# Layer two of a two-layer kernel: its second product as seven integer block products per pair of row blocks, and its first weights loaded during the last tile of layer one

## The chip, the cores and the metric

The kernel runs on the eight cores of one Trainium2 chip. Each core takes one of eight sequences (4096 rows of 1024 numbers) and all cores run the same program; nothing is exchanged. The time is the device time of the slowest core, in microseconds (us). Three runs of the kernel before gave a median of 2000.1 us (1999.34 to 2007.12).

## The reference, cut to what matters

```python
# layer 1: x = x + attn_like(layernorm(x)): a recurrence over time and a gated product (silu(z w1) * (z w3)) w2
# layer 2:
def act_quant(x):      # one scale per row
    scale = 127.0 / clip(max(abs(x), axis=-1), 1e-05)
    return clip(round(x * scale), -128, 127) / scale
def weight_quant(w):   # one scale for all of w, values -1, 0, 1
    scale = 1.0 / clip(mean(abs(w)), 1e-05)
    return clip(round(w * scale), -1, 1) / scale
def bitlinear(x, w, b):
    return einsum('bsd,fd->bsf', act_quant(rmsnorm(x)), weight_quant(w)) + b
h = gelu(bitlinear(layernorm(x), w1, b1))     # 1024 -> 4096, the "first product"
x = x + bitlinear(h, w2, b2)                  # 4096 -> 1024, the "second product"
```

Both operands of the second product are small integers: the rows are whole numbers from -127 to 127 and the weights are -1, 0 or 1. So sums and differences of blocks of them are exact in 16 bits (rows) and in 8 bits (weights).

## The kernel before, in words

The program has five instruction streams (TensorE, VectorE, ScalarE, GpSimd, SyncE), each written out by hand in its own function (`pe_prog`, `dve_prog`, `act_prog`, `pool_prog`, `sync_prog`). There is no scheduler. Every stream runs in the order of its code and waits for semaphores of the others.

Layer one works on 16 tiles of 256 rows. A tile is 22 slices of the gate and value products (`gate_val(t, fs)`, psG, L845), followed by the down product (`down`, psO, L857). Work for the neighbouring tiles stands between the slices: statistics, the recurrence, turning blocks (L866). Layer two's weights are read and reduced to -1, 0, 1 in 128 pieces of 128x512 during tiles 6 to 15: VectorE compares a piece with two thresholds (`tern`, L1147 and L1152), GpSimd stores it to DRAM as 8-bit numbers (L490) and loads the next (L485). The rows of a finished tile are quantised (`quant`, L1124 and L1134) and stored to DRAM (`store_xq`). The buffer R that they leave from is then written again by ScalarE for the next tile (`u`, L631), and TensorE turns that (`turn_u`, L866).

Layer two works on 32 blocks of 128 rows. `up(i)` is the first product of block i, in 8 groups of 8 matmuls of 512 columns. Four PSUM banks are free for them, so the group after next but two waits for VectorE's `pre` (L1311). `pre` scales and adds the bias, ScalarE takes gelu and the sum of squares (L769, L776), VectorE the largest number (`hmax`, L1320). GpSimd's `chain(i)` makes the block's scale out of five one-column instructions (L586 to L598). VectorE quantises (`quant_h`, L1325 and L1330) and transposes in 32x32 squares (L1232); SyncE's 16 small DMAs (`move_h`) finish the transposition into HQT. `dn(i)` is the second product, 64 matmuls (L995), and `final` reads it out of PSUM (L1372) onto the residual XO, to which `skip_b` (L1363) has added b2. The rows xqh are loaded from DRAM, transposed (`squares_x`) and moved in the same way into XQT.

TensorE's order in layer two is up(0), up(1), and then up(i+2), dn(i) for every i. All of layer two's buffers lie over layer one's, so the loads of its weights wait: `f1q` until the last gate product has been done (GpSimd, L567), `f2q` until the last weight has been stored.

## Time and profile before

| | |
|---|---|
| median of three runs | 2000.1 us (1999.34 to 2007.12) |
| profiled execution, span of the slowest core (core 1) | 2002.2 us |
| spans of the eight cores | 1986.1 to 2002.2 us |
| granted TensorE clock, mean over the span, dies 0 and 1 | 0.993 and 0.989 of full |
| TensorE busy with matmuls | 1915.6 us (96%) |
| VectorE, ScalarE, GpSimd busy | 65%, 37%, 23% |
| chain of work that ended last | TensorE 76%, DMA 8%, VectorE 5%, issue 4% |

The own time of the profiled execution is known by its span alone, from the first to the last instruction of the slowest core: 2002.2 us, 2.1 us above the median of the runs. A matmul's busy time in this profile is longer than the step from one matmul to the next, since they are pipelined; the steps are read from start times. Times within the execution count from the start of the span. The last gate product ends at about 1080 us; what follows is layer two with the end of layer one's last tile.

### The profile page before, as it was taken

The numbers are of one execution on the slowest core, as the hardware profiler recorded it, in microseconds if no ns is written. First come the engines' busy times: TensorE is split into PE (matmuls) and PEld (weight loads), VectorE is DVE, ScalarE is ACT, GpSimd is POOL, SyncE is SP. The second block draws the span as 40 slices with busy tenths as digits, with TensorE's granted clock in tenths as the row PEclk, the third lists the DMA queues.
The fourth block names the chain that finished last, engine by engine and source line by source line (L and its number), as shares of the span: only waits on it lengthen the run. The fifth ranks groups of instructions, "written<-read, shape, count | busy, mean of one in ns | idle before, by whom it ended". The sixth has DMA issues, their size and how long they took to land.

```text
span 2002.2 us, 36852 instructions; the slowest of 8 cores (1986.1 to 2002.2 us)
## 1 busy us (share of the span) xinstructions
PE 1915.6 (96%) x11906; PEld 1141.3 (57%) x11906; DVE 1307.3 (65%) x1950; ACT 733.9 (37%) x1590; POOL 465.6 (23%) x931
## 2 busy tenths in 40 slices
PE   3898999999999999999999799999999999999999
PEld 2665776678766776677765344444444444444444
DVE  4416555456777777777875877676666766676763
ACT  3113665663222322232321534443334433344431
POOL 2002212113443444344445111101111111111010
PEclk8899999999999999999999999999999999999999
DMA  9942566552433243324336744444444444444432
GB/s 199 170 80 86 164 182 191 157 170 91 120 120 98 80 127 113 109 78 131 119 101 189 212 96 105 105 105 80 98 95 101 103 91 89 96 99 103 93 72 76
DMA packets 411966, 234.97 MB, mean 117 GB/s; under 512 B 354304, under 2 KB 355328, under 8 KB 410368
## 3 DMA queue, kind: packets, MB, share of 16 engines
q1 hardware_dynamic: 375872, 135.35, 26.9%
q0 software_dynamic: 17472, 63.72, 13.3%
q10 hardware_dynamic: 18432, 33.56, 6.0%
q8 instruction: 96, 1.57, 0.3%
q14 instruction: 94, 0.77, 0.1%
HBM read 157.82 MB, written 50.33 MB: 104 GB/s over the span
## 4 chain that ended last, share of the span: by engine, by line
PE 76%; DMA 8%; DVE 5%; issue 4%; POOL 3%; SPq 2%; ACT 2%; DVEq 0%; ACTq 0%; POOLq 0%
PE psO L995 22%; PE psG L845 20%; PE psG L980 15%; PE psO L857 8%; PE psBU L980 5%; DMA w<-w13T 2%; SPq L291 2%; PE psO L814 1%; PE psBU L796 1%; DMA f1h<-TO 1%; DMA B2T<-b 1%; PE psO L899 1%; DMA f2h<-TO 1%; DMA TQ<-f2T 1%; DVE X L1099 1%
## 5 line engine op out<-in xcount | busy, mean ns | idle before, releaser
L845 PE MATMUL psG<-ZT,w 128*128 128x256 bf16 x5376 | 617.2, 275 | 29.1 <-DVE GV L1091 17.7
L845 PEld LDWEIGHTS psG<-ZT,w 128*128 128x128 bf16 x5376 | 524.8, 99 | 114.0 <-issue 43.9
L995 PE MATMUL psO<-f2q,HQT 128*128 128x512 fp8e4 x2048 | 447.9, 380 | 0.0
L980 PE MATMUL psG<-f1q,X 128*128 128x512 fp8e4 x1536 | 342.1, 379 | 3.7 <-DVE PRE L1311 3.6
L995 PEld LDWEIGHTS psO<-f2q,HQT 128*128 128x128 bf16 x2048 | 200.9, 98 | 242.5 <-issue 1.9
L769 ACT ACTIVATE H<-PRE 128x512 f16<-128x512 f32 x256 | 160.9, 629 | 463.4 <-DVE PRE L1311 459.1
L857 PE MATMUL psO<-w2sb,GV 128*128 128x512 bf16 x1256 | 285.4, 380 | 0.0
L657 ACT ACTIVATE GS<-psG 128x256 bf16<-128x256 f32 x352 | 133.3, 381 | 413.0 <-PE psG L845 406.4
L980 PEld LDWEIGHTS psG<-f1q,X 128*128 128x128 bf16 x1536 | 149.6, 98 | 186.2 <-issue 6.7
L1091 DVE TENSOR_TENSOR GV<-GS,psG 128x256 bf16<-128x256 bf16 x336 | 140.1, 417 | 169.4 <-ACT GS L657 164.8
L857 PEld LDWEIGHTS psO<-w2sb,GV 128*128 128x128 bf16 x1256 | 119.6, 98 | 160.1 <-issue 32.0
L1311 DVE SCALAR_TENSOR_TENSOR PRE<-psG,SC,B1T 128x512 f32<-128x512 f32 x192 | 142.4, 743 | 90.7 <-PE psG L980 85.7
L1320 DVE TENSOR_REDUCE MX<-H 128x1 f32<-128x512 f16 x256 | 173.1, 676 | 10.9 <-ACT H L769 10.8
L776 ACT ACTIVATE SQJ<-H 128x512 bf16<-128x512 f16 x256 | 161.3, 630 | 40.9 <-ACT H L769 8.8
L586 POOL TENSOR_SCALAR R<-MR 128x1 f32<-128x1 f32 x32 | 29.6, 924 | 476.5 <-DVE MR L1359 476.5
L1152 DVE SCALAR_TENSOR_TENSOR TO<-TQ,SM,TM 128x512 fp8e4<-128x512 f32 x128 | 96.3, 753 | 61.1 <-DMA f1h<-TO 25.6
L980 PE MATMUL psBU<-f1q,X 128*128 128x512 fp8e4 x512 | 121.6, 381 | 7.1 <-DVE PRE L1311 7.1
L678 ACT ACTIVATE TQ<-TQ 128x512 f32<-128x512 f32 x128 | 79.6, 625 | 37.4 <-DMA TQ<-f1T 23.0
L1372 DVE SCALAR_TENSOR_TENSOR XO<-psO,IV,XO 128x512 f32<-128x512 f32 x64 | 46.7, 731 | 68.2 <-PE psO L995 68.2
L1325 DVE TENSOR_SCALAR H<-H,G 128x4096 f16<-128x4096 f16 x32 | 41.2, 1286 | 75.2 <-POOL G L598 75.2
L980 PEld LDWEIGHTS psBU<-f1q,X 128*128 128x128 bf16 x512 | 50.0, 98 | 68.4 <-issue 8.7
L445 POOL TENSOR_SCALAR SM<-SM 128x1 f32<-128x1 f32 x32 | 36.4, 1139 | 190.1 <-ACT R L648 190.0
(108 smaller groups left out, 1659.4 us busy)
## 6 DMA issues: line engine op xcount, KB each, us to landing
HQT<-HB SPq DMA_DIRECT2D x512, 64.0 KB, 2.1
X<-x SPq DMA_DIRECT2D x32, 512.0 KB, 4.7
xoh<-X SPq DMA_DIRECT2D x32, 512.0 KB, 4.5
TQ<-f1T ACTq DMA_DIRECT2D x64, 256.0 KB, 3.7
TQ<-f2T ACTq DMA_DIRECT2D x64, 256.0 KB, 3.4
TQ<-f1T POOLq DMA_DIRECT2D x64, 256.0 KB, 3.8
TQ<-f2T POOLq DMA_DIRECT2D x64, 256.0 KB, 3.9
XO<-xoh SPq DMA_DIRECT2D x32, 512.0 KB, 3.4
```

The costliest lines, as they stand in the source:

```text
L657: e.activation(out=GS[n % 3][0:fsz, :], in_=psG[n % 3][0:fsz, 0:TT], func=AF.Silu).then_inc(a_si, 1)
L678: e.activation(out=TQ[i % NTQ][:], in_=TQ[i % NTQ][:], func=AF.Abs, accum_out=SUMS[:, i:i + 1]).then_inc(a_abs, 1)
L769: e.activation(out=H[i % 2][:, g * 512:(g + 1) * 512], in_=PRE[n % 3][:], func=AF.Gelu).then_inc(a_h, 1)
L776: e.activation(out=SQJ[:], in_=H[i % 2][:, g * 512:(g + 1) * 512], func=AF.Square, accum_out=MS8[:, g:g + 1]).then_inc(a_hsq, 1)
L845: mm = e.matmul(psG[n % 3][0:fsz, k * TT:(k + 1) * TT], w13[:, at:at + fsz], ZT[:, c, :], start=(c == 0), stop=(c == NC - 1))
L857: mm = e.matmul(psO[b][:, h * 512:(h + 1) * 512], gvs(t, fs)[:, b * 128:(b + 1) * 128], w2sb[0:fsz, fs, h * 512:(h + 1) * 512], start=(fs ...
L980: mm = e.matmul(PS6[n % 4][:], XQT[i % 2][:, c // 2, :, c % 2], f1q[:, c, g * 512:(g + 1) * 512], start=(c == 0), stop=(c == NC - 1))
L995: mm = e.matmul(PS7[i % 2][h], HQT[i % 3][:, fc // 2, :, fc % 2], f2q[:, fc, h * 512:(h + 1) * 512], start=(fc == 0), stop=(fc == F2 // 12 ...
L1091: e.tensor_tensor(out=gvs(t, fs), in0=GS[n % 3][0:fsz, :], in1=val, op=ALU.mult).then_inc(v_gv, 1)
L1152: e.scalar_tensor_tensor(out=TO[i % 2][:], in0=w[:], scalar=TH[:, 1, wi:wi + 1], in1=TM[:], op0=ALU.is_lt, op1=ALU.subtract, reverse1=True ...
L1311: e.scalar_tensor_tensor(out=PRE[n % 3][:], in0=PS6[n % 4][:], scalar=SC[i % 2][:], in1=B1T[:, g * 512:(g + 1) * 512], op0=ALU.mult, op1=A ...
L1320: e.tensor_reduce(out=MX8[:, g:g + 1], in_=H[i % 2][:, g * 512:(g + 1) * 512], axis=AX.X, op=ALU.max, apply_absolute_value=True).then_inc( ...
```

## The change

Two blocks of rows form a pair, a 2 by 2 matrix A of blocks (two row blocks, and the 4096 inner elements in two halves). The second weights are a 2 by 2 matrix B (two inner halves, two halves of 512 columns). Instead of eight block products (2 x 64 matmuls) the pair takes seven (7 x 16 matmuls), on sums of blocks. The sums of B (T1 to T4) are made once, in layer one, and stored in 8 bits. The sums of A (S1 to S4) are made for each pair by four instructions of VectorE on 2048 16-bit numbers. They are worked through in the order A11, S1, S2, A12, S3, S4, A22 (the first operand's name stands for the product). S1 and S2 are summed behind groups 3 and 5 of the pair's second `first`, S3 and S4 behind its end. The products pile up in three PSUM banks, and VectorE adds a bank onto XO at each of its stages (`take`), seven times per pair instead of four.

What else moves:

- TensorE's order: up(0), up(1), the last tile's `down`, and then up(2p), up(2p+1) and the seven products of the pair before.
- The weights' pieces are rounded (multiply, add, min, max) instead of compared, and ScalarE makes the 8-bit numbers (`tern_out`, two slices after VectorE; GpSimd stores after three). A group of four pieces of the second weights also makes its four sums.
- The rows of layer one's output are transposed in 32x32 squares in `quant`, and stored by four DMAs in pieces of 64 numbers instead of one DMA; they are loaded by four DMAs straight into XA. `squares_x` and its 16 small DMAs are gone.
- f1q and b1 are loaded by SyncE within the last tile, from its slice 5 on. f2q is loaded by GpSimd in seven parts of four DMAs: four after the last gate product, three after the last `down`.
- `skip_b` goes from VectorE to GpSimd; PRE has four buffers instead of three, XO and IV four.

```diff
@@ constants
+DN_ORDER = (0, 4, 5, 1, 6, 2, 3)
+    BANK = {0: 0, 5: 0, 6: 0, 3: 0, 4: 1, 2: 1, 1: 2}
@@ pe_prog
-        def dn(i):
-            if i < 2:
-                q.wait_ge(v_ev, 2 * (NT - 1) + i + 1)
+        def product(p, P):
+            n = DN_AT[P]
...
+            if P == S2:
+                q.wait_ge(v_dn, 7 * p + DN_AT[A11] + 1)
+            if P == S3:
+                q.wait_ge(v_dn, 7 * p + DN_AT[S2] + 1)
+            if P == S4:
+                q.wait_ge(v_dn, 7 * p + DN_AT[S1] + 1)
+            if P == A22:
+                q.wait_ge(v_dn, 7 * p + DN_AT[S3] + 1)
...
+            for ch in range(16):
+                mm = e.matmul(psD[BANK[P]], stationary(p, P, ch), f2q[n][:, ch, :],
+                              start=(ch == 0 and P in (A11, S1, A12)),
...
         for i in range(2):
             up(i)
-        for i in range(NB):
-            if i + 2 < NB:
-                up(i + 2)
-            dn(i)
+        for b in range(2):
+            for h in range(2):
+                down(NT - 1, b, h)
+        for p in range(1, NB // 2 + 1):
+            for i in range(2 * p, min(2 * p + 2, NB)):
+                up(i)
+            for P in DN_ORDER:
+                product(p - 1, P)
@@ dve_prog
+            e.tensor_scalar(out=R[b][:].bitcast(FP16), in0=Tb[b][:], scalar1=-MAGIC, scalar2=None,
+                            op0=ALU.add).then_inc(v_qr, 1)
+            q.wait_ge(v_qr, k + 1)
+            squares(R[b][:], v_q)
...
+        def sums(p, P):
...
+            e.tensor_tensor(out=flat(operand(p, P)), in0=flat(operand(p, a)),
+                            in1=flat(operand(p, b)), op=op).then_inc(v_ss, 1)
...
+        def take(p, P):
...
+            q.wait_ge(p_dn, 7 * p + n + 1)
...
+            e.scalar_tensor_tensor(out=x, in0=psD[BANK[P]], scalar=IV[i % 4][:], in1=x,
+                                   op0=ALU.mult, op1=ALU.add).then_inc(v_dn, 1)
...
+        for p in range(1, NB // 2 + 1):
+            i = 2 * p
+            if i < NB:
+                first(i)
+                first(i + 1)
...
+            sums(p - 1, S3)
+            sums(p - 1, S4)
+            take(p - 1, A11)
+            if i < NB:
+                quant_h(i)
+            for P in (S1, S2, A12):
+                take(p - 1, P)
+            if i < NB:
+                quant_h(i + 1)
+            for P in (S3, S4, A22):
+                take(p - 1, P)
@@ pool_prog
+        q.wait_ge(p_o, NB)
+        for n in range(4, 7):
+            load_f2(n)
+        for b in range(2):
+            stats_e(NT - 1, b)
+            if b:
+                scale_in(2)
+            scale_e(NT - 1, b)
+        for p in range(1, NB // 2 + 1):
...
+            skip_b(i - 2)
+            skip_b(i - 1)
+            if i < NB:
+                scale_in(i + 1)
+                chain(i)
+                chain(i + 1)
@@ sync_prog
+                q.wait_ge(p_val, NG * t + 5)
+                e.dma_start(out=B1T[:], in_=brow(b1d, F2)).then_inc(d_b1, 16)
+                for g in range(8):
+                    q.wait_ge(p_val, NG * t + (5 if g == 0 else 9 if g < 5 else 13))
...
+                    for k in range(4):
+                        e.dma_start(out=f1q[32 * k:32 * (k + 1), g].rearrange(
```

TensorE, middle of layer two, before. psG and psBU are the four banks of the first product, HQT the quantised rows, psO the banks of the second product:

```order
L980 MATMUL psG<-f1q,X 128x512 x24
L980 MATMUL psBU<-f1q,X 128x512 x8
L980 MATMUL psG<-f1q,X 128x512 x24
L980 MATMUL psBU<-f1q,X 128x512 x8
L995 MATMUL psO<-f2q,HQT 128x512 x64
```

The same place now, with buffer numbers. AB holds a pair's four blocks, SS three of the four sums (the fourth lies in AB01), f2q0 to f2q6 the seven weight blocks:

```order
L1121 MATMUL psBU<-f1q,XA0 128x512 x8
L1149 MATMUL psO0<-f2q0,AB00 128x512 x16
L1149 MATMUL psO0<-f2q1,SS0 128x512 x16
L1149 MATMUL psO0<-f2q2,SS1 128x512 x16
L1149 MATMUL psO1<-f2q3,AB00 128x512 x16
L1149 MATMUL psO0<-f2q4,SS2 128x512 x16
L1149 MATMUL psO0<-f2q5,AB01 128x512 x16
L1149 MATMUL psO0<-f2q6,AB01 128x512 x16
L1121 MATMUL psG0<-f1q,XA1 128x512 x8
```

Sixteen matmuls per pair are gone; two first products (128 matmuls) stand in a row, and then all of the pair's second product (112).

VectorE, from the end of a first product to the next `pre`, before:

```order
L1358 TENSOR_REDUCE MR<-MX 128x1
L1359 TENSOR_REDUCE MR<-MS 128x1
L1363 TENSOR_TENSOR XO<-XO,B2T 128x1024
L1325 TENSOR_SCALAR H<-H,G 128x4096
L1330 TENSOR_SCALAR HQ<-H 128x4096
L1232 STREAM_TRANSPOSE HB<-HQ 128x2048
L1372 SCALAR_TENSOR_TENSOR XO<-psO,IV,XO 128x512 x2
L1311 SCALAR_TENSOR_TENSOR PRE<-psG,SC,B1T 128x512 x2
```

And now, from the end of the pair's two first products:

```order
L1494 TENSOR_REDUCE MR<-MX 128x1
L1495 TENSOR_REDUCE MR<-MS 128x1
L1522 TENSOR_TENSOR SS<-AB 128x2048
L1522 TENSOR_TENSOR AB<-AB,SS 128x2048
L1537 SCALAR_TENSOR_TENSOR XO<-psO,IV,XO 128x512
L1500 TENSOR_SCALAR H<-H,G 128x4096
L1503 TENSOR_SCALAR H<-H 128x4096
L1305 STREAM_TRANSPOSE H<-H 128x2048
L1537 SCALAR_TENSOR_TENSOR XO<-psO,IV,XO 128x512 x3
```

Behind the last of these rows the three rows of the quantisation (L1500, L1503, L1305) and the L1537 x3 come once more. Both quantisations of the pair and all seven `take`s now stand beside the seven products.

GpSimd at the end of layer one, now. f2q4 to f2q6 are the last three parts of the second weights, SM the small statistics of the last tile's output:

```order
L681 TENSOR_SCALAR IV1<-MR,SW 128x1
L692 DMA f2q4<-f2h 32x8x1024 x4
L692 DMA f2q5<-f2h 32x8x1024 x4
L692 DMA f2q6<-f2h 32x8x1024 x4
L514 TENSOR_SCALAR SM<-SM 128x1
L516 TENSOR_SCALAR SM<-SM 128x1
L519 TENSOR_TENSOR SM<-SM,NEGH 128x1
L528 TENSOR_SCALAR SM<-SM 128x1
```

Before, the statistics of the last tile stood behind the sixteen loads of f1q (L567), which began at the last gate product; now they stand behind twelve loads that wait for the last `down`.

## Rows read from the trace of the kernel before

**Rows 1.** Busy time by engine, steady layer two; TensorE, its loads, VectorE, ScalarE, GpSimd.

```profile
1458.20:1513.40 55.20, 55.20 (x257) 25.02 (x256) 37.76 (x51) 21.60 (x48) 6.46 (x14) 1.00 0.44 96
```

**Rows 2.** Chain that ended last: start, length, what.

```profile
1403.94 13.81 PE psO L995 x64
...
1956.47 41.45 PE psO L995 x192
```

**Rows 3.** Timeline of TensorE, end of layer one and start of layer two.

```profile
1080.26 19.89 PE L857 MATMUL psO<-w2sb,GV 128*128 128x512 bf16 x88
1100.08 5.36 PE L980 MATMUL psG<-f1q,X 128*128 128x512 fp8e4 x24
...
1154.11 15.00 PE L995 MATMUL psO<-f2q,HQT 128*128 128x512 fp8e4 x64
```

**Rows 4.** Groups of instructions by form, 1250 to 1900 us: busy us, mean ns, idle before.

```profile
L1320 DVE TENSOR_REDUCE MX<-H 128x1 f32<-128x512 f16 x189 | 127.7, 676 | 5.6 <-ACT H L769 5.6
...
L1311 DVE SCALAR_TENSOR_TENSOR PRE<-psG,SC,B1T 128x512 f32<-128x512 f32 x144 | 107.1, 743 | 71.4 <-PE psG L980 71.4
...
L1232 DVE STREAM_TRANSPOSE HB<-HQ 128x2048 f32<-128x2048 f32 x23 | 53.2, 2311 | 4.0 <-DVE HQ L1330 4.0
...
L1372 DVE SCALAR_TENSOR_TENSOR XO<-psO,IV,XO 128x512 f32<-128x512 f32 x48 | 35.0, 730 | 37.9 <-PE psO L995 37.9
L1325 DVE TENSOR_SCALAR H<-H,G 128x4096 f16<-128x4096 f16 x23 | 29.6, 1287 | 57.5 <-POOL G L598 57.5
L1330 DVE TENSOR_SCALAR HQ<-H 128x4096 bf16<-128x4096 f16 x23 | 28.2, 1226 | 4.0 <-DVE H L1325 4.0
```

**Rows 5.** Timeline of VectorE behind the first product that ends at 1403.94.

```profile
1406.65 0.15 DVE L1359 TENSOR_REDUCE MR<-MS 128x1 f32<-128x8 f32 x1
1406.72 1.22 DVE L1363 TENSOR_TENSOR XO<-XO,B2T 128x1024 f32<-128x1024 f32 x1
```

**Rows 6.** One tile's instructions (MR), 1250 to 1900 us: ns least/median/most.

```profile
L586 POOL TENSOR_SCALAR R<-MR x23: 190/1028/1057, 1268.8 to 1876.9; 128x1 f32<-128x1 f32 x23
```

**Rows 7.** Groups of instructions by form, layer one, 600 to 1000 us.

```profile
L1152 DVE SCALAR_TENSOR_TENSOR TO<-TQ,SM,TM 128x512 fp8e4<-128x512 f32 x79 | 59.5, 753 | 37.4 <-DMA f1h<-TO 17.3 <-DVE TM L1147 10.6 <-DMA f2h<-TO 9.5
L1091 DVE TENSOR_TENSOR GV<-GS,psG 128x256 bf16<-128x256 bf16 x132 | 54.9, 416 | 32.6 <-ACT GS L657 31.7 <-issue 0.2
...
L1099 DVE TENSOR_TENSOR X<-X,psO 128x1024 f32<-128x1024 f32 x12 | 14.6, 1217 | 0.2
```

**Rows 8.** DMA issues over the whole span: count, size of one, median us to landing.

```profile
HQT<-HB SPq DMA_DIRECT2D x512, 64.0 KB, 2.1
...
xqh<-R SPq DMA_DIRECT2D x32, 256.0 KB, 3.7
```

**Rows 9.** Timeline of SyncE's queue: one block's 16 small moves.

```profile
1415.77 10.45 SPq L291 DMA_DIRECT2D HQT<-HB  x16
```

**Rows 10.** Timeline of GpSimd, end of layer one.

```profile
1081.11 11.87 POOL L567 DMA_DIRECT2D f1q<-f1h  x16 [2.79 <-PE psG L838]
```

**Rows 11.** Timeline of VectorE, the last tile's output.

```profile
1093.19 0.21 DVE L1111 BATCH_NORM_AGGREGATE SM<-SM 128x2 f32<-128x12 f32 x1
...
1100.31 0.69 DVE L1134 TENSOR_SCALAR R<-T 128x1024 bf16<-128x1024 f32 x1 [0.17 <-DVE T L1124]
1100.92 1.21 DVE L1099 TENSOR_TENSOR X<-X,psO 128x1024 f32<-128x1024 f32 x1
...
1103.69 0.21 DVE L1111 BATCH_NORM_AGGREGATE SM<-SM 128x2 f32<-128x12 f32 x1
```

**Rows 12.** Timeline of VectorE in tile 12: the end of quantising a block.

```profile
863.54 0.69 DVE L1134 TENSOR_SCALAR R<-T 128x1024 bf16<-128x1024 f32 x1 [0.17 <-DVE T L1124]
```

**Rows 13.** Timeline of ScalarE in tile 12: R written anew.

```profile
868.37 1.24 ACT L631 ACTIVATE R<-X,SM 128x1024 bf16<-128x1024 f32 x1 [1.21 <-POOL SM L436]
```

**Rows 14.** Timeline of TensorE in tile 12: R turned.

```profile
870.09 0.61 PE L866 MATMUL psO<-IDB,R 128*128 128x128 bf16 x8
```

**Rows 15.** Who waited for whom, 200 to 1080 us: us in total, times, longest.

```profile
PE psG L845 <- DVE GV L1091: 17.7, 20, 2.6
```

More of the change, by code:

```diff
@@ L30 @@
 PIECES = [(0, c * 128, j * 512) for c in range(8) for j in range(8)]
-PIECES += [(1, c * 128, j * 512) for c in range(32) for j in range(2)]
+PIECES += [(1, k * 1024 + h * 512 + m * 128, j * 512) for k in range(4) for m in range(4)
+           for h, j in ((0, 0), (0, 1), (1, 1), (1, 0))]
 NPC = len(PIECES)
+NF1P = 64
+A11, A12, S4, A22, S1, S2, S3 = range(7)
+B11, B21, B22, T4, T1, T2, T3 = range(7)
+DN_ORDER = (0, 4, 5, 1, 6, 2, 3)
+DN_AT = {P: n for n, P in enumerate(DN_ORDER)}
 NTQ = 4
@@ L263, in build @@
     SKIP = ((P2_FIRST, 2), (P2_FIRST, 6))
+    TERN_OUT = {t: tuple(fs + 2 for fs in TERN[t] if (t, fs) not in SKIP) for t in range(NT)}
+    TERN_STORE = {t: tuple(fs + 3 for fs in TERN[t] if (t, fs) not in SKIP) for t in range(NT)}
     def gvs(t, fs):
@@ new lines, in store_out @@
+        def store_out(i):
+            p, b = divmod(i, 2)
+            q.wait_ge(v_dn, 7 * p + DN_AT[(S4, A22)[b]] + 1)
+            e.dma_start(out=rows(out, i), in_=XO[i % 4][:]).then_inc(d_out[i % 4], 16)
+        for i in range(3):
+            q.wait_ge(d_to[i], 16 * ((NPC - NF1P) // 4))
+        for i in range(NTQ):
+            q.wait_ge(d_ts[i], 16 * (NPC // 4))
+        e.dma_start(out=B2T[:], in_=brow(b2d, D)).then_inc(d_b2, 16)
+        q.wait_ge(p_o, NB)
+        for i in range(2):
+            load_ab(i)
@@ L413, in pool_prog @@
+        for i in range(4):
+            e.wait_ge(d_out[i], 16 * (NB // 4))
     def pool_prog(e):
@@ L961, in pe_prog @@
                     y(t + 1, fs - 18)
+            if last:
+                continue
             for h in range(2):
                 down(t, 0, h)
-            if not last:
-                for b in range(2):
-                    turn_z(t + 1, b)
+            for b in range(2):
+                turn_z(t + 1, b)
             for h in range(2):
@@ new lines, in sums @@
+        def sums(p, P):
+            for b in range(2):
+                q.wait_ge(*moved(2 * p + b))
+            if p:
+                q.wait_ge(p_dn, 7 * p)
+            else:
+                for s in range(4):
+                    q.wait_ge(d_xo[s], 16 * (NT // 2))
+                q.wait_ge(a_v, 2 * NT)
+            n = (S1, S2, S3, S4).index(P)
+            a, b, op = ((S4, A22, ALU.add), (S1, A11, ALU.subtract), (A11, S4, ALU.subtract),
+                        (A12, S2, ALU.subtract))[n]
+            if n:
+                q.wait_ge(v_ss, 4 * p + n)
+            e.tensor_tensor(out=flat(operand(p, P)), in0=flat(operand(p, a)),
+                            in1=flat(operand(p, b)), op=op).then_inc(v_ss, 1)
@@ new lines, in first @@
+        def first(i):
+            for g in range(8):
+                pre(i, g)
+                if g:
+                    hmax(i, g - 1)
+                if i == 1 and g == 3:
+                    quant_h(0)
+                if i == 2 and g == 2:
+                    peak(NT - 1, 1)
+                if i == 2 and g == 4:
+                    quant(NT - 1, 1)
+                if i >= 2 and i % 2 and g in (3, 5):
+                    sums(i // 2 - 1, (S1, S2)[g // 5])
+            hmax(i, 7)
+            peaks(i)
@@ new lines, in dve_prog @@
+        for p in range(1, NB // 2 + 1):
+            i = 2 * p
+            if i < NB:
+                first(i)
+                first(i + 1)
+            else:
+                sums(p - 1, S1)
+                sums(p - 1, S2)
+            sums(p - 1, S3)
[9 more added lines that the diff above has]
+                take(p - 1, P)
```

539 lines of the change are left out of this document (303 added, 236 removed).

## The prediction

> **What bounds the kernel now.** I read the share of busy time by stretch first, then the chain of waits, then the timelines around the end of layer one, and last the groups of instructions. In steady layer two TensorE is busy for all 55.2 us of four groups of 64 matmuls, and VectorE for 37.8 us, 68% [rows 1]. The chain is TensorE alone there: 64 matmuls in 13.81 us, so 0.2158 us a matmul, at full granted clock [rows 1, 2], and the last 192 without a gap [rows 2]. So layer two is worth what its matmuls are worth, as long as VectorE keeps up. The exception is its start. The last `down` takes 19.8 us, up to 1100.1; up to the first `dn` at 1154.1 there are 54.0 us for three first products of 13.8 us [rows 3]. 12.6 us are lost waiting for VectorE. Layer one's TensorE lost only 17.7 us to VectorE over most of its length [rows 15].
>
> **What is removed.** 16 pairs times 16 matmuls are 256; times 0.2158 us that is 55.2 us, all on the path. VectorE loses `skip_b` (1.22 us a block [rows 5]) and the transposition of the rows; neither bounded anything.
>
> **The new steady state.** A pair is 128 matmuls of first products, 27.6 us, and seven products of 3.45 us, 24.2 us. In the first part VectorE has per group a `pre` of 0.743 and an `hmax` of 0.676 us [rows 4] against TensorE's 1.73, and four banks between them. S1 and S2 fit into its 0.3 to 0.45 us of slack per group, but for about 0.25 us left at the end. Before, VectorE's largest-number and sum instructions ended 2.9 us behind the last matmul (1406.80 against 1403.94) [rows 2, 5]; I take 3.1.
>
> A sum is two 16-bit inputs of 2048 numbers, which no row shows. VectorE's instruction with two inputs takes 0.416 us for 256 numbers and 1.217 for 1024 [rows 7], 1.05 ns a number, which would make 2.29 us. The other end is the rate of the 16-bit instruction on 4096 numbers in 1.287 us [rows 4]: 0.28 ns a number above a fixed 0.15, so 0.7 us. Two packed numbers per step lie between: 0.15 + 2048/2 x 1.05 ns = 1.22 us. I take that, since the one-input row shows that 16-bit numbers are packed at all.
> The Trainium skill, "VectorE: DVE Perf Modes", section on the perf-mode tier table, gives a 16-bit `tensor_tensor` in SBUF half the rate of a one-input instruction, 1224 ns for 2048. By it the sum is what I took.
>
> Count from the last matmul of the first products. Peaks end at 3.1 us, S3 at 4.3, S4 (it waits for S3) at 5.7, `take(A11)` at 6.4. TensorE wants that one at 6.9, before it adds S2 into the same bank: 0.5 to spare. The quantisation (1.29, 1.23 and 2.31 us, 0.17 between them, the step behind an own result [rows 4, 12]) ends at 11.6, `take(S1)` and `take(S2)` (0.73 each) at 12.9; TensorE wants S2's at 13.8. `take(A12)` ends at 14.6, the second quantisation at 19.7, `take(S3)` at 20.4; TensorE wants it at 20.7. The last margin is thin, so I charge 0.3 us a pair, 4 us for the fifteen; ends: 0, and 2.6 us a pair (below).
>
> **The start of layer two.** After the last gate product at 1080.3 come two first products (27.6) and the `down` (19.8): until 1127.7. The weights f1q should be there, since their loads now begin in the tile. Then TensorE can do four groups of up(2), to 1134.6, and needs VectorE. VectorE cannot start `first(2)`, as it stands behind the last tile's output, and that behind GpSimd, which issues twelve loads first. Sixteen took 11.87 us [rows 10], so twelve take 8.9: to 1136.6. From the statistics' end (1093.4) to R written (1101.0), GpSimd's, ScalarE's and VectorE's parts took 7.6 us [rows 11]; with the transposition of 1024 16-bit numbers (a quarter of rows 4's 2.31 and a fixed part, 0.7): 8.0 from 1136.6, so 1144.6. Adding and statistics of the other block, 1100.9 to 1103.9, take 3.0 [rows 11]; GpSimd's statistics and scale 1.6, `pre` 0.8: 1150.0. TensorE waits 15.4 us. With 1 us at up(0), 1.6 for the second block's peak and quantisation inside `first(2)`, and 2.5 for the first pair, which starts with VectorE late: 20.5 us against 12.6 before, so +8. Ends: -8 (if the loads' issue is quick) and +20.
>
> **The last pair.** With no first product left between, TensorE waits for the last block's quantised rows. They are ready at 20.4 us in the count above; before that SyncE's queue moves the pair's first block from 11.6 on. Each block takes 16 issues, 10.5 us [rows 9], and 2.1 us to land [rows 8]: 22.1, 32.6, 34.7. S1 is summed at 36. TensorE is through with A11 at 24.2 + 3.5 = 27.7: 8.3 us, and 1.0 more where S2 waits for `take(A11)` behind all four sums. +9, ends 0 and +13.
>
> **Layer one.** R is free when its store has landed. Before: R written at 864.23, 3.7 us to landing [rows 8, 12], 867.9, and GpSimd's number released ScalarE at 868.37 [rows 13]; TensorE turned R at 870.09, 0.5 after ScalarE's end [rows 14]. Now: 0.17 + 0.70 for the transposition, four issues at 0.65 (10.45/16 [rows 9]), 2.1 to land from the last: 864.23 + 0.87 + 1.95 + 2.1 = 869.15. ScalarE starts 0.8 later, TensorE 0.3 to 0.5: 13 tiles, 6 us. ScalarE's conversions stand ahead of the recurrence's copy; I add 3. In the last tile a piece's way to DRAM has one more engine in it and shares the DMAs with 6 MB of weights: 5. Together +14. VectorE's own work for pieces changes little: two instructions a piece before (0.75 the longer one [rows 7]), two and up to two more now. Ends: -10 (some of the 17.7 us of rows 15 goes, and nothing comes) and +30.
>
> **Sum.** Against the profiled execution: 2002.2 - 55.2 + 4 + 8 + 9 + 14 = 1982.0. Its span is 2.1 us above the median of the runs; I take that off again only in part, since the terms are rough: 1981.
>
> **The rivals.**
> (A) VectorE becomes the bound. If a sum takes 2.29 us, S3 and S4 alone put `take(A11)` 2.1 later, and what S1 and S2 leave another 1.0: 9.5 against 6.9. 2.6 us on each of fifteen pairs in place of 0.3, 35 us more, and 4 at the last pair: 2020, slower. It decides from about 1.8 us a sum. For it: VectorE's share rises from 68% to about 84% of 51.8 us. Against it: the packed 16-bit rows.
> (B) GpSimd holds VectorE up. GpSimd's R waits: 190 ns at the least and 1028 in the median [rows 6], about the rest of the `skip_b` on VectorE that runs at the same time [rows 5]. So the two can shut each other out. `skip_b` is now on GpSimd, twice per pair, beside the quantisations, and no row has its price there: 1.22 us if it were as fast as VectorE. If an instruction of the quantisation waits for one of them and they take twice that, 2.4 us against margins of 0.9 and 0.3, it is 1.5 to 2 us a pair, 25 us: 2006, no change.
> The Trainium skill, "SBUF — State Buffer", section "Who interferes with whom", states that VectorE in a two-port mode and GpSimd exclude each other for a whole instruction. By that rule it would be this case wherever the two meet; in my count they meet beside the transposition mostly.
> (C) Layer one pays more: the pieces' longer way (a load waits for its buffer's store, which waits for ScalarE two slices later) makes VectorE late at each of nine tiles' ends by 2 us, beyond the slack of three psG banks: +18, 1999, no change.
> (D) The joins are cheaper: nothing lost in layer one, and the start hidden as well as before: 1981 - 14 - 8 = 1959.
> That the seven products do not save their sixteen matmuls could only be if waits stood in their place; that is A or B.
>
> **Chances.** Forecast 0.52 (own range 1968 to 1994), D 0.12, A 0.11, B 0.11, C 0.14. About 0.5%, 10 us, is what a measurement can tell from no change: the border is 1990. The forecast's case gives 0.47 faster, 0.05 same; D 0.12 faster; A 0.10 slower, 0.01 same; B 0.03, 0.06, 0.02; C 0.04, 0.09, 0.01. Sum: faster 0.66, same 0.21, slower 0.13. The range 1956 to 2008 leaves out A and little else.
>
> **What would show it.** The step from one pair to the next in the chain: 52.1 us if right, over 54 for A or B. In A a sum's row has 2.3 us, and TensorE waits before S2; in B the wait stands before S3 or A22, and one of the quantisation's instructions is longer than 1.3 us. A wait of about 15 us in up(2), with GpSimd's loads ahead of it, shows the start; one of 8 us before S1 of the last pair the end. In layer one the last gate product should end at 1090 to 1098. The prediction is wrong if steady pairs are right and the time is not below 1990, or if the start costs over 30 us.

## The result and the profile after

The changed kernel takes 2137.5 us (median of four executions, 2135.2 to 2142.4) where the kernel before takes 2003.0 us in the same comparison (median of four): a ratio of 1.068, 95% interval 1.065 to 1.070. The forecast was 1981 us, faster than before; the kernel is 134 us slower than before, and the range (1956 to 2008) does not hold it.

The profiled execution has 2134.3 us on its slowest core, 132.1 more than before. Where they are is told by one view, busy time by stretch. The columns are those of [rows 1]. Stretches are cut at the starts of `down`, so that a tile's stretch reaches from the `down` before it to its own and holds the pieces at the end of the tile before. The rows are tiles 3 to 6; tiles 8 to 14 (tile 7, 75.2 us, is left out); the last tile, 15, up to the first product of layer two; and layer two in three parts: start, steady pairs, last pairs.

```profile
249.24:513.81 264.57, 253.33 (x1957) 184.53 (x1954) 146.78 (x241) 147.84 (x361) 53.34 (x113) 0.99 0.54 152
589.03:1122.28 533.25, 465.08 (x3418) 329.52 (x3416) 353.31 (x625) 182.75 (x326) 210.11 (x395) 0.94 0.33 95
1122.28:1226.91 104.63, 68.53 (x450) 45.68 (x448) 56.59 (x105) 24.15 (x46) 39.19 (x74) 0.84 0.57 154
1226.91:1391.80 164.89, 133.71 (x585) 57.63 (x585) 104.80 (x143) 63.31 (x141) 46.75 (x82) 0.92 0.57 117
1391.80:2068.88 677.08, 675.81 (x3122) 303.56 (x3121) 532.85 (x690) 274.75 (x624) 181.77 (x208) 1.00 0.43 91
2068.88:2134.30 65.42, 51.72 (x225) 22.21 (x223) 29.63 (x33) 2.60 (x6) 10.50 (x8) 0.91 0.30 65
```

The same view of the kernel before, for tiles 3 to 6, tiles 7 to 14 and the last tile:

```profile
240.79:496.49 255.70, 251.61 (x1957) 183.78 (x1955) 142.64 (x234) 145.25 (x357) 53.42 (x116) 1.00 0.54 159
496.49:1014.52 518.03, 506.96 (x3907) 365.88 (x3905) 393.79 (x649) 153.49 (x281) 225.59 (x416) 1.00 0.35 107
1014.52:1080.26 65.74, 60.90 (x450) 43.25 (x448) 48.60 (x84) 14.35 (x30) 30.57 (x54) 0.97 0.45 129
```

Read them so. Layer one ended at 1080.3 us and now ends at 1226.9: +146.7. A tile with pieces of layer two's weights took 518.0 / 8 = 64.8 us and takes 533.3 / 7 = 76.2 us; the last tile took 65.7 us and takes 104.6. VectorE's busy time in such a tile is 50.5 us (353.31 / 7) against 49.2 before (393.79 / 8), so it has hardly more to do; it waits, and TensorE waits for it. TensorE's own work takes longer too: a matmul's mean busy time is 136 ns in tiles 8 to 14 (465.08 us for 3418) against 130 ns before (506.96 for 3907), at a granted clock of 0.94 against 1.00. Layer two took 921.9 us and takes 907.4: -14.5 us, where -34 was forecast. Its steady part is as forecast: 677.08 us for thirteen pairs are 52.1 us a pair, and TensorE is busy for all of it. VectorE is at 79% there.

In the chain that ended last a steady pair stands as plainly as in [rows 2] (start, length, what), with no engine but TensorE in it:

```profile
1391.96 20.74 PE psO L1149 x96
1412.70 0.08 issue
1412.78 3.61 PE psO L1149 x16
...
1444.02 20.73 PE psO L1149 x96
```

What TensorE waited for in layer one (here from 240 to 1227 us) answers to [rows 15], where 17.7 us stood for 200 to 1080 us:

```profile
PE psG L985 <- DVE GV L1249: 103.7, 30, 10.3
PE psO L1006 <- ACT R L744: 16.5, 10, 3.1
```

The waits name VectorE. The chain names what was late behind it. This is the chain through the end of one tile (the `down` starts at 818.2):

```profile
832.80 2.75 DMA f1h<-TQ
835.59 0.49 issue
836.09 0.50 POOL TQ L544
836.62 2.68 DMA f1h<-TQ
```

It is a loop: a store of 64 KB takes 2.7 us to land (the time from its issue to the signal that it is complete), GpSimd then issues the load that waited for it (`load_2`, 0.5 us with 0.5 ahead of it), and at once the next store, for which the next load waits. Such a step takes 3.8 us, four times in a row here. Seven loads in a row, issued from 826.6 to 853.9, each waited for a landing, and from the load ahead of them (822.7) to the last the seven steps took 31.2 us. The timeline of GpSimd at the same place shows what is queued behind it; the number in brackets is the wait:

```profile
847.58 0.54 POOL L544 DMA_DIRECT2D TQ<-f2T  x1 [2.78 <-DMA f1h<-TQ]
848.11 0.54 POOL L549 DMA_DIRECT2D f1h<-TQ  x1
853.87 0.54 POOL L544 DMA_DIRECT2D TQ<-f2T  x1 [5.23 <-DMA f1h<-TQ]
854.40 0.55 POOL L549 DMA_DIRECT2D f1h<-TQ  x1
854.97 0.20 POOL L514 TENSOR_SCALAR SM<-SM 128x1 f32<-128x1 f32 x1
```

At the end of tile 11 of the kernel before, the store stands ahead of the load, and the load behind it waits for nothing:

```profile
833.70 0.62 POOL L490 DMA_DIRECT2D f2h<-TO  x1 [3.26 <-DVE TO L1152]
834.32 0.54 POOL L485 DMA_DIRECT2D TQ<-f2T  x1
```

L514 is `stats_e`, the row statistics of the tile's second block. VectorE had written its input by 848.3; GpSimd came to it at 855.0. ScalarE's `centre` waits for it, `silu` stands behind `centre`, and VectorE's gate product and TensorE behind that. One row each of ScalarE, VectorE and TensorE:

```profile
856.30 1.15 ACT L778 ACTIVATE T<-X,SM 128x1024 f32<-128x1024 f32 x1 [9.51 <-POOL SM L519]
...
857.89 0.42 DVE L1249 TENSOR_TENSOR GV<-GS,psG 128x256 bf16<-128x256 bf16 x1 [6.78 <-ACT GS L770]
...
858.46 11.24 PE L985 MATMUL psG<-ZT,w 128*128 128x256 bf16 x80 [5.94 <-DVE GV L1249]
```

The Trainium skill, "DMA: Bandwidth & Descriptors", section "Anatomy of one DMA — SWDGE (gpsimd) path", says that a DMA engine never waits on a semaphore: the wait is held by the sequencer that issues it, before dispatch, and most of a small transfer's roughly 2 us is the time to its completion signal. The rows agree: the wait stands on GpSimd, and it is 2.7 us of a 64 KB store.

The start of layer two, on TensorE, answers to [rows 3]:

```profile
1274.36 5.35 PE L1121 MATMUL psG<-f1q,XA 128*128 128x512 fp8e4 x24
...
1296.03 5.66 PE L1121 MATMUL psG<-f1q,XA 128*128 128x512 fp8e4 x16 [14.59 <-DVE PRE L1477]
...
1316.67 7.31 PE L1121 MATMUL psG<-f1q,XA 128*128 128x512 fp8e4 x24 [10.35 <-DMA XA<-xqh]
...
1329.78 7.03 PE L1121 MATMUL psG<-f1q,XA 128*128 128x512 fp8e4 x24 [4.08 <-DVE PRE L1477]
```

The first wait was forecast (15.4 us). The second and third were not. SyncE's queue shows where the input of block 3 stood: behind the 32 moves of H and two stores, although its own data had been in DRAM for a long time.

```profile
1274.56 34.53 SPq L426 DMA_DIRECT2D AB<-H  x32
1309.20 1.03 SPq L353 DMA_DIRECT2D xoh<-X  x2
1310.38 2.83 SPq L367 DMA_DIRECT2D XA<-xqh  x4
```

The third wait is again GpSimd's queue: the scale of block 3 (L659) stands behind two `skip_b`, and these behind the loads of their rows.

```profile
1323.78 4.64 POOL L687 TENSOR_TENSOR XO<-XO,B2T 128x1024 f32<-128x1024 f32 x2 [18.26 <-DMA XO<-xoh]
1328.52 0.26 POOL L659 TENSOR_SCALAR SC<-IA,SW 128x1 f32<-128x1 f32 x1
```

### The profile page after: what moved, and what is told of

Read it like the earlier page. It is cut to its first block, busy times and chain, and to the rows that moved or that the text cites. A ratio compares the mean times of both kernels' runs of the same rounds, so it can differ in the third digit from the quotient of the medians.

```text
span 2134.3 us, 36652 instructions; the slowest of 8 cores (2116.3 to 2134.3 us)
## 1 busy us (share of the span) xinstructions
PE 1906.4 (89%) x11650; PEld 1131.5 (53%) x11650; DVE 1381.0 (65%) x2093; ACT 795.9 (37%) x1702; POOL 606.7 (28%) x1024
## 4 chain that ended last, share of the span: by engine, by line
PE 58%; DMA 15%; issue 8%; POOL 6%; DVE 6%; SPq 3%; ACT 3%; DVEq 0%; POOLq 0%; ACTq 0%
PE psO L1149 17%; PE psG L1121 15%; PE psG L985 12%; PE psO L997 5%; PE psBU L1121 5%; DMA f1h<-TQ 5%; DMA f2h<-TQ 4%; SPq L426 3%; DMA w<-w13T 2%; POOL TQ L544 1%; DMA xqh<-R 1%; PE psO L954 1%; PE psBU L936 1%; DVE SM L1178 1%; DMA TQ<-f1T 1%
## 5 line engine op out<-in xcount | busy, mean ns | idle before, releaser
L1121 PE MATMUL psG<-f1q,XA 128*128 128x512 fp8e4 x1536 | 347.8, 383 | 30.5 <-DVE PRE L1477 18.9
L1121 PEld LDWEIGHTS psG<-f1q,XA 128*128 128x128 f16 x1536 | 151.2, 99 | 217.0 <-issue 40.5
L1149 PE MATMUL psO<-f2q,AB 128*128 128x512 fp8e4 x1024 | 231.1, 379 | 2.3 <-DVE XO L1537 1.1
L1149 PE MATMUL psO<-f2q,SS 128*128 128x512 fp8e4 x768 | 174.3, 383 | 10.2 <-DVE SS L1522 8.8
L1149 PEld LDWEIGHTS psO<-f2q,AB 128*128 128x128 f16 x1024 | 99.2, 98 | 126.5 <-issue 9.5
L813 ACT ACTIVATE TQ<-TQ,SM 128x512 fp8e4<-128x512 f32 x112 | 80.7, 721 | 216.3 <-DVE TQ L1315 85.8
L1537 DVE SCALAR_TENSOR_TENSOR XO<-psO,IV,XO 128x512 f32<-128x512 f32 x112 | 81.4, 737 | 83.2 <-PE psO L1149 83.2
L1149 PEld LDWEIGHTS psO<-f2q,SS 128*128 128x128 f16 x768 | 74.7, 99 | 104.8 <-issue 19.6
L1312 DVE TENSOR_SCALAR TQ<-TQ,SM 128x512 f32<-128x512 f32 x128 | 61.9, 483 | 101.7 <-DMA TQ<-f2T 59.3
L1121 PE MATMUL psBU<-f1q,XA 128*128 128x512 fp8e4 x512 | 120.9, 379 | 0.6 <-DVE PRE L1477 0.6
```

The costliest lines, as they stand in the source:

```text
L813: e.activation(out=TB[x], in_=TQ[x][:], func=AF.Identity, bias=NEGM, scale=1.0, saturate=False).then_inc(a_tb, 1)
L1121: mm = e.matmul(PS6[n % 4][:], xa(i, ch), f1q[:, g, ch, :], start=(ch == 0), stop=(ch == NC - 1))
L1149: mm = e.matmul(psD[BANK[P]], stationary(p, P, ch), f2q[n][:, ch, :], start=(ch == 0 and P in (A11, S1, A12)), stop=(ch == 15), skip_group ...
L1537: e.scalar_tensor_tensor(out=x, in0=psD[BANK[P]], scalar=IV[i % 4][:], in1=x, op0=ALU.mult, op1=ALU.add).then_inc(v_dn, 1)
```

## The experiments

The main theory (T1): GpSimd's queue, where a load waits for a store issued just ahead of it. Its rivals for the long tiles: the longer way over ScalarE (T2), more work for VectorE (T3), the layer-two input's transposition and four stores (T4), the early loads of layer two's weights in the last tile (T5). T6 is the start of layer two. (The expectations count a tile by its pieces: what they call tiles 7 to 10 shows in the stretches of tiles 7 to 11, and the sums in those of 12 to 14.) Changes are compared as ratios to the kernel before in the same comparison, with 95% intervals, and turned into us by 2000; stretches are read from the traces.

**wait_in_before** puts the wait into the kernel before, and with it the place of the load as the changed kernel has it: ahead of the store, and one step later than before.

```diff
 def load_2(i):
     if i < NTQ:
         q.wait_ge(p_th, 1)
+    else:
+        j = i - NTQ
+        q.wait_ge(v_tn, j + 1)
+        q.wait_ge(d_ts[j % 2], 16 * (j // 2 + 1))
...
-    store_2(i)
-    if i + NTQ < NPC:
-        load_2(i + NTQ)
+    if i and i + 3 < NPC:
+        load_2(i + 3)
+    store_2(i)
```

> The kernel before with nothing but the wait added: its load of piece i+3 is issued just ahead of the store of piece i and waits until the store of piece i-1 has landed, as in the changed kernel. No other work, no longer way, the same thresholds on VectorE. Theory 1: tiles 7 to 14 grow from 64.8 us by 8 to 11 us each, and the last tile by 10 to 40: 2003 + 80 to 130 = 2083 to 2133 us. Theories 2 and 3: the wait costs at most 1 us a tile, 2003 to 2013 us.

Measured: 1.038 (1.036 to 1.040), 2073.6 us. The eight tiles and the last one:

```profile
500.06:1069.36 569.30, 522.03 (x3907) 373.80 (x3905) 392.98 (x649) 153.32 (x281) 219.35 (x416) 0.96 0.31 98
1069.36:1155.06 85.70, 66.41 (x451) 44.85 (x448) 48.51 (x84) 14.24 (x30) 31.16 (x55) 0.90 0.33 101
```

71.2 us a tile against 64.8, and 85.7 against 65.7, with VectorE's and ScalarE's busy time unchanged to a microsecond. Layer one ends 74.8 us later (1155.06 against 1080.26), half of what it lost in the changed kernel. Neither ScalarE's conversion (T2) nor more work for VectorE (T3) is in this kernel. The load's later place, which T2 names too, is; the next run keeps it and takes only the wait away. In size this missed: the tiles grew by 6.4 us, not by 8 to 11, and the time stays below the 2083 to 2133 us expected.

**own_bytes** takes the wait away for the first weight's 64 pieces, by giving ScalarE another place to write to (TO, idle then):

```diff
+    elif i - NTQ < NF1P:
+        q.wait_ge(a_tb, PB[i - NTQ] + 1)
     else:
         q.wait_ge(d_ts[i % NTQ], 16 * (i // NTQ))
...
-    e.dma_start(out=weight_part(i), in_=TB[i % NTQ])
+    own = TO[i % 3][:] if i < NF1P else TB[i % NTQ]
+    e.dma_start(out=weight_part(i), in_=own)
```

> The changed kernel, but for the 64 pieces of the first weight ScalarE writes its 8-bit result into the three TO buffers, which are idle until the second weight. The load of piece i+4 then waits for ScalarE's conversion of piece i alone and no longer for its store to land. The pieces of the second weight (from tile 11 on) are as they were. Theory 1 (GpSimd's queue: the load stands behind a store that it has itself just issued, 3.8 us a piece at a tile's end): tiles 7 to 10 fall from 76.1 us to 65 to 68 us, the later ones stay, so 2137 - 40 = about 2097 us (2090 to 2107). Theory 2 (the longer way over ScalarE and the later load itself) and theory 3 (more work for VectorE): tiles 7 to 10 stay within 2 us of 76.1, 2130 to 2140 us.

Measured: 1.042 (1.038 to 1.046), 2088.0 us. Tiles 7 to 11 with the first weight's pieces, tiles 12 to 14, and the last:

```profile
511.63:835.02 323.39, 315.82 (x2442) 229.25 (x2440) 234.93 (x420) 137.24 (x240) 142.45 (x263) 1.00 0.39 109
835.02:1062.77 227.75, 198.58 (x1466) 140.51 (x1464) 165.30 (x290) 75.59 (x136) 100.05 (x184) 0.96 0.33 99
1062.77:1170.94 108.17, 72.21 (x451) 47.82 (x449) 56.99 (x105) 24.07 (x46) 38.56 (x74) 0.79 0.59 149
```

64.7 us a tile, the value of before, with ScalarE's conversions, the later loads and the new stores of the layer-two input all still there. The changed kernel took 76.2 us for such tiles (380.9 / 5), so the wait makes the difference, and neither T2, T3 nor the later load does. The gain is a little larger than expected (2090 to 2107 us). The later tiles stay at 75.9; they keep the wait, but they have the sums of the second weights as well, so that this stretch alone would not tell the two apart.

**store_first** keeps the wait and turns the order round, so that two landings overlap:

```diff
 if i < NF1P or n == 0:
-    if i and i + 3 < NPC:
-        load_2(i + 3)
     if i < NF1P:
         store_b(i)
+    if i and i + 3 < NPC:
+        load_2(i + 3)
```

and likewise in the other two steps that hold a load.

> The changed kernel with one order turned round on GpSimd: in each step of the pieces the stores of the piece are issued ahead of the loads. The load of piece i+3 still waits for the store of piece i-1, but the store of piece i is by then under way, so two landings overlap. Theory 1: a step at a tile's end falls from 3.8 us to about the landing alone (2.75 us), 1 us on each of seven pieces and the statistics as much earlier: 5 to 7 us a tile over nine tiles and as much or more in the last, 2137 - 60 = about 2077 us (2060 to 2100). Theories 2 and 3: nothing changes on ScalarE or VectorE, so 2130 to 2140 us.

Measured: 1.038 (1.035 to 1.041), 2070.9 us. Tiles of the first weight take 66.5 us (332.66 / 5), those with sums 73.5 (220.61 / 3). The order of store and load gives 59 us back (1.0675 - 1.038). In the traces nearly all of it lies in tiles 7 to 14 (553.3 us against 608.5); the last tile, where as much or more per tile was expected, stayed at 104.7 us.

**xq_in_before** puts the other part into the kernel before: the transposition of R in place, and its store in four DMAs of 128-byte pieces.

```diff
-    e.dma_start(out=rows(xqh, 2 * t + b), in_=R[b][:]).then_inc(d_xq[b], 16)
+    for a in range(4):
+        e.dma_start(out=xqs[2 * t + b, :, :, a], in_=R[b][32 * a:32 * (a + 1)].rearrange(
+            "p (c n) -> p c n", n=64)).then_inc(d_xq[b], 16)
```

> The kernel before with the 8-bit-exact layer-two input stored as the changed kernel stores it: one more transposition in place by VectorE (2 x 1 for each tile) and four DMAs of 128-byte pieces in place of one of whole rows. Layer two then reads values in another order, so that the output isn't the reference's; its work and time are the same. Theory 4 (this is what made tiles 3 to 6 of the changed kernel 2.2 us longer, by the wait of ScalarE's centring of the next tile for the store): +2.0 to +2.4 us a tile from tile 3 to 15, +25 to +30, 2028 to 2033 us. Rival: the tiles grew through ScalarE's other order; then 2003 to 2009 us.

Measured: 1.016 (1.013 to 1.019), 2030.5 us: +32 us by the medians, +24.6 in the profiled execution's layer one. T4 holds in this kernel. Here is what ScalarE waits for ahead of R in tiles 3 to 6, before and now:

```profile
ACT R L631 <- DMA xqh<-R: 2.0, 1, 2.0
ACT R L636 <- DMA xqh<-R: 15.1, 5, 4.5
```

Tiles 3 to 6 take 269.0 us against 255.7, 3.3 us more each; tiles 7 to 14 take 527.2 against 518.0, 1.2 more each. In own_bytes tiles 3 to 6 show the cost too (265.5 us), tiles 7 to 11 do not. Why it is smaller where pieces of the weights are worked on was not tested.

**both_in_before** has the two edits above in one kernel and asks whether they add.

> The kernel before with wait_in_before's wait and xq_in_before's transposition and four stores together; the output isn't the reference's, as there. Nothing else of the change is in it. If the two costs are separate they add: 78 + 33, ratio about 1.054, 2105 to 2115 us, tiles 6 to 14 at 72 to 74 us. Rival (the second hides in the first, since a tile that waits for its pieces gives ScalarE time to wait for the store of the layer-two input): 2075 to 2090 us, tiles at 70 to 72 us.

Measured: 1.054 (1.051 to 1.056), 2106.6 us. In layer one the wait made 74.8 us (1155.06 against 1080.26), the store 24.6, the sum 99.4; both together end it at 1180.4, +100.2. They add, also in the tiles that have the wait: tiles 7 to 14 take 579.9 us against 569.3 in wait_in_before.

```profile
1089.77:1180.43 90.66, 68.53 (x451) 46.43 (x449) 50.34 (x86) 14.44 (x30) 31.07 (x55) 0.87 0.36 96
```

**late_weights** moves the bias row and the first weights of layer two out of the last tile.

```diff
-    q.wait_ge(p_val, NG * t + 5)
+    q.wait_ge(p_val, NG * NT)
     e.dma_start(out=B1T[:], in_=brow(b1d, F2)).then_inc(d_b1, 16)
```

> The changed kernel, but the bias row of 2 MB and the first weights (4 MB) of layer two are loaded only after the last gate product, not in the last tile. Theory 5 (these loads crowd the DMA queues, so that each piece of the last tile waits longer for its load and store): from the last full tile's down product to the last gate product 104.6 us falls to 80 to 88 us, and 15 to 20 us of it come back because the first up product then waits for its weights: 2137 - 20 + 18 = about 2135 us (2125 to 2145). Rival (the last tile is long because its 13 pieces come one a slice and each takes the long way through four buffers and three engines): the stretch stays at 100 to 106 us, and the time grows to 2150 to 2158 us.

Measured: 1.074 (1.072 to 1.077), 2152.1 us. The last tile falls from 104.6 to 87.4 us, as T5 said, and TensorE then waits longer than I had put down:

```profile
1227.28 3.34 PE L1120 MATMUL psG<-f1q,XA 128*128 128x512 fp8e4 x8 [18.90 <-DMA f1q<-f1h]
1238.16 3.57 PE L1120 MATMUL psG<-f1q,XA 128*128 128x512 fp8e4 x8 [7.55 <-DMA f1q<-f1h]
1244.02 3.50 PE L1120 MATMUL psG<-f1q,XA 128*128 128x512 fp8e4 x8 [2.28 <-DMA f1q<-f1h]
```

28.7 us against 17.2 gained, so that the time lies above T5's 2125 to 2145 us, although T5 had the tile right. The early loads are worth having, and they cost 17 us in a tile that lives by its pieces' transfers.

**start_order** turns two orders round at the start of layer two: `load_xa(3)` goes ahead of `load_ab(0)`, and `scale_in(i + 1)` ahead of the two `skip_b`.

```diff
+load_xa(3)
 q.wait_ge(p_o, NB)
 for i in range(2):
     load_ab(i)
 for b in range(2):
     store_xo(NT - 1, b)
-load_xa(3)
...
+if i < NB:
+    scale_in(i + 1)
 skip_b(i - 2)
 skip_b(i - 1)
 if i < NB:
-    scale_in(i + 1)
     chain(i)
```

> The changed kernel with two orders turned round at the start of layer two: SyncE issues the load of the input of row block 3 ahead of the 32 DMAs that transpose H (not behind them and two stores), and GpSimd scales block i+1 ahead of its two additions of the skip row (which wait for their loads). Theory 6 (the waits of 10.4 us for XA and 4.1 us behind VectorE's wait for the scale are only queue order): 12 to 15 us less, 2137 - 14 = about 2123 us. Rival (VectorE, loaded at this place with both quantisations and the end of layer one, is late by as much): 0 to 4 us less, 2133 to 2137 us.

Measured: 1.064 (1.060 to 1.067), 2128.2 us, 8 less by the ratios, whose intervals touch, and 8.5 less in layer two by the traces (898.9 us in place of 907.4). That lies between the 12 to 15 expected and the rival's 0 to 4. Layer one, which this edit does not touch before its last tile, ended at 1238.5 in this execution, 11.6 us later than in the changed kernel's, most of it in tiles 3 to 6; so much can one execution's trace differ from another's. What TensorE waits for until 1400 us:

```profile
PE psG L1122 <- DVE PRE L1478: 16.0, 3, 14.6
PE psO L1150 <- DVE XO L1538: 5.4, 1, 5.4
```

Both unforeseen waits are gone; 5.4 us came up in their place at the first pair, where VectorE's `take(A11)` is late. T6 is right on the cause, and a good third of the gain was given back.

**start_spread** also spreads VectorE's work between blocks 1 and 2 over the groups of blocks 2 and 3:

```diff
-quant_h(1)
-for b in range(2):
-    add_out(NT - 1, b)
-    stats_out(NT - 1, b)
...
+                if i == 2 and g == 1:
+                    quant_h(1)
+                if i == 2 and g in (3, 5):
+                    add_out(NT - 1, (g - 3) // 2)
+                    stats_out(NT - 1, (g - 3) // 2)
```

> start_order's kernel, and VectorE's work between the second and the third row block (quantisation of block 1, last two additions of layer one, their statistics, peak and quantisation) spread between the groups of the third block and the first of the fourth, ScalarE's two centrings with it. Theory: the wait of 14.6 us of the third up product goes to 2 to 5 us, and some of it comes back where pair 0 then waits for its transposed operands: 5 to 10 us less than start_order, about 2115 us. Rival: the same work is on the same engine and every later step waits for it; no change against start_order, 2120 to 2124 us.

Measured: 1.071 (1.068 to 1.075), 2143.3 us, 16 slower than start_order. One wait became several:

```profile
PE psG L1122 <- DVE PRE L1478: 27.8, 5, 19.8
PE psO L1150 <- DVE XO L1538: 7.8, 1, 7.8
```

The theory fell. Ahead of the longest wait VectorE waits 16.47 us for ScalarE's gelu, and ScalarE had waited 38.90 us until SyncE's moves had emptied the buffer H. In start_order the quantisation of block 1 and the first of the additions ran on VectorE ahead of this group; now they stand behind it.

**combo_1** is own_bytes, store_first and start_order together.

> own_bytes, store_first and start_order together. If they add: tiles 6 to 10 at 64.6 us and tiles 11 to 14 at 72 (66 + the quad's 6), the last tile still 105: layer one 1226.9 - 57 - 13 = 1157, and 14 us from the start of layer two: 2137 - 84 = about 2053 us (2045 to 2062).

Measured: 1.035 (1.033 to 1.037), 2074.1 us, 20 above what I expected. own_bytes and store_first take the same wait away, so in tiles 7 to 11 they do not add (332.6 / 5 = 66.5 us here against 64.7 in own_bytes), tiles 12 to 14 take 74.4 and the last 99.4.

**no_sums** leaves out T1 to T4: all 128 pieces go the way of own_bytes. On VectorE, and with it every place that tells the second weight's pieces from the first's:

```diff
-if i < NF1P or i % 4 == 0:
-    return
+return
```

> combo_1 without the four sums T1 to T4 of the second weight: all 128 pieces go the way of the first 64 (ScalarE's 8-bit result into the TO buffers, one store each), and layer two loads parts of B in place of the sums, so that the output isn't the reference's. Theory 7 (what is left in tiles 11 to 14 is the sums: VectorE busy 55 us of a tile against 47, three more stores in four pieces, and the wait for the landed store, which only these tiles still have): tiles 11 to 14 fall from 74 us to 65 to 67 us and the last tile from 99 us to 82 to 88 us: 2074 - 32 - 14 = about 2028 us (2018 to 2042). Rival (the tiles are long for something else that the changed kernel added): under 10 us less, 2064 to 2074 us.

Measured: 1.015 (1.012 to 1.018), 2027.6 us. Tiles 12 to 14 and the last:

```profile
842.27:1037.73 195.46, 190.13 (x1466) 137.37 (x1464) 139.42 (x249) 82.97 (x145) 85.90 (x156) 1.00 0.36 107
1037.73:1121.21 83.48, 62.70 (x451) 43.53 (x449) 43.97 (x85) 27.61 (x51) 30.60 (x57) 0.96 0.65 174
```

65.2 us a tile against 74.4, and 83.5 against 99.4 in the last. So 9 us a tile and 16 in the last are the sums together with the wait that only their pieces still had. How it divides between these two was not tested.

**no_last_tile** takes the pieces out of combo_1's last tile, 15 a tile from tile 7 on.

```diff
-P2 = {t: range(11 + 13 * (t - 7), 11 + 13 * (t - 6)) for t in range(7, 16)}
+P2 = {t: range(11 + 15 * (t - 7), min(11 + 15 * (t - 6), NPC)) for t in range(7, 15)}
...
-TERN[NT - 1] = (2, 4, 6, 8, 9, 10, 11, 12, 13, 14, 15, 16, 17)
+for t in range(7, NT):
+    TERN[t] = (2, 4, 6, 9, 12, 14, 15, 17)
```

> combo_1 with the pieces of the last tile moved into the tiles before: eight slices of tiles 7 to 14 take a piece (six before), so 15 a tile in place of 13, the last 12 in tile 14 and none in the last tile. If the last tile is long because of its pieces (their wait and the crowded DMA queues), it falls from 99 us to 66 to 70 us; the eight tiles pay 1 to 3 us each for two more pieces: 2074 - 31 + 15 = about 2058 us (2045 to 2068). Rival: the tiles with a piece in eight slices lose as much as the last gains, 2070 to 2080 us.

Measured: 1.045 (1.042 to 1.048), 2085.5 us, 21 slower than combo_1 by the ratios. The last tile falls to 59.7 us (1168.0 - 1108.3), but the tiles with sums rise to 77 to 85 us and the others to 69. The rival holds, and the loss is larger than it said.

**no_last_no_sums** is both.

> no_last_tile and no_sums together; the output isn't the reference's. What is left of the changed kernel's layer one is then ScalarE's conversions, the stores of the layer-two input in four DMAs and the early weights. If the account is complete, layer one ends within 20 us of the kernel before (1080 + 5 to 20 by the four DMAs), and with 14 + 9 us less in layer two the kernel is level with the kernel before: 1985 to 2015 us. Rival: something else is missing from the account and it stays over 2025 us.

Measured: 1.021 (1.019 to 1.024), 2043.0 us: outside what I expected, and where the rival put it. Layer one ends at 1115.2, 35 behind the kernel before, of which 23 are tiles 7 to 14 (541.1 us with 15 pieces each, against 518.0). After a last tile of 59.7 us the early weights come too late: TensorE waits 18.1 us for them. The account of the waits is therefore not the whole of what the change costs. Of the 35 us, 17.9 had come up by the start of tile 7 and the last tile gave 6.0 back. What makes the tiles with 15 pieces longer stays open.

No version here beats the kernel before. The best with the whole computation is combo_1 at 1.035, hardly to be told from store_first at 1.038.

## Why the prediction was wrong, by its own steps

**Layer one, +14 forecast, +146.7 measured.** This step failed, and it is nearly the whole error: with the measured value in its place the sum would have missed by 20. The traces and runs divide it so: the wait in GpSimd's queue +74.8 (wait_in_before) and the store of the layer-two input +24.6 (xq_in_before), which add up to the 100.2 of both_in_before; +17.2 for the weights in the last tile (late_weights). What is left, 29 us, lies in tiles 7 to 14, 3.6 us each above both_in_before (608.5 us from 513.8 to 1122.3, against 579.9). The sums are not needed for it: tiles 8 to 10, which have none, are 3.3 us each above both_in_before (229.2 us against 219.2). It goes with the wait, since own_bytes' tiles have none of it; whether ScalarE's conversions make it together with the wait was argued, not shown. All these shares are differences of single traces, and start_order shows that layer one can differ by 10 us between two of them.

In the prediction's words the failing term is "a piece's way to DRAM has one more engine in it", with 5 us in the last tile and nothing elsewhere. Rival C did name the wait ("a load waits for its buffer's store"), with "2 us at each of nine tiles' ends". I had sized it as a delay that a piece has once. It is a rate: at a tile's end seven loads follow one another, each needs the store issued just ahead of it to land, and the landing time is paid seven times on one in-order queue. From rows of before it could have been worked out. Two issues at 0.74 (11.87/16, [rows 10]) and a landing of 2.1 to 3.7 us [rows 8] are 3.6 to 5.2 us a piece, 25 to 36 us for seven, against the `down` (19.9 us, [rows 3]) and three groups of gate products (5.4 us in the trace of after) that TensorE has in hand: no slack. The seven steps took 31.2 us, and the statistics stand at their end. The prediction asked what stands behind an added wait for the loads and for ScalarE, but not for GpSimd's own queue, where `stats_e` is.

The rest of the layer-one step: "TensorE 0.3 to 0.5" later a tile by the four stores was 2 us a tile in xq_in_before, so that term too was four times too small, and 24.6 us where 6 stood. I had counted the way of one block at one place in tile 12; [rows 13] show that there ScalarE was released by GpSimd. Elsewhere the store was the later one: in tiles 3 to 6 of xq_in_before ScalarE waited for it five times, 15.1 us in all.

**Removed matmuls, -55.2 us.** Right: a steady pair takes 52.1 us against 55.2, the 3.45 us of sixteen matmuls less and 0.3 more.

**New steady state, +0.3 us a pair.** Right: thirteen pairs in 677.1 us are 52.08 us each, and 240 matmuls of 0.2158 us are 51.79. The 0.29 us lie where the margin was thinnest, at the seventh product (A22): 0.08 us of issue, and 3.61 us for its sixteen matmuls in place of 3.45. `take(S3)` ended 20.5 us behind the first products there (at 1464.6, from 1444.0), against the 20.4 counted and the 20.7 at which TensorE wants it; but the trace names no wait, so that the cause of the 0.29 us is not shown. The sum of two 16-bit inputs, the term with the wide bounds, measured 1.22 us, the value taken; rival A (2.29 us) was not so:

```profile
L1522 DVE TENSOR_TENSOR SS<-AB x32: 1215/1221/1226, 1334.0 to 2108.0; 128x2048 f16<-128x2048 f16 x32
```

**Rival B**, GpSimd beside VectorE: the additions take 2.35 us (range 1.22 to 2.4), and the second quantisation's first instruction, which began 0.4 us before they ended, took 1.50 us in place of 1.28. The margins held it. That is a short meeting; what a whole addition beside that instruction would cost, no run shows.

```profile
1450.43 1.28 DVE L1500 TENSOR_SCALAR H<-H,G 128x4096 f16<-128x4096 f16 x1
...
1458.68 1.50 DVE L1500 TENSOR_SCALAR H<-H,G 128x4096 f16<-128x4096 f16 x1
```

**The start of layer two, +8 forecast.** Waits and slower matmuls behind them came to 37.9 us (1226.9 to 1364.2, less four first products of 13.8, the `down` of 19.8 and a pair's products of 24.4), against 20.5 forecast: +25 over the 12.6 of before in place of +8. The wait of 15.4 us is there, 14.59; GpSimd's twelve loads took 7.0 us in place of 8.9. Missing was SyncE's queue: 32 moves took 34.5 us where I had used 10.45 for 16, and the input of block 3 behind them was not in the count at all. start_order took both waits away by order alone, and showed 5.4 us of VectorE's lateness under them.

**The last pair, +9.** Nearly right: waits of 1.1 and 8.8 us, and about 3 us more with the slower matmuls behind them, 13 in all.

## What to carry to other kernels

A wait for a DMA costs nothing once the transfer has landed, but a landing for each piece if the same queue has just issued it (2.7 us of each 3.8 us step here): before putting load and store of one buffer in a row, count the landings per stretch and set them against what the consumer has in hand. When a buffer is reused for the result, the load of the next piece inherits the store's landing; issue stores first, or keep the small result apart. List what stands behind an added wait on the waiting engine itself, small statistics included, and on the queues of the DMA issuers.
